# Mixing products of two key groups issued together in every second step of attention

## What was changed

The mix is taken out of the inner loop. After the second half of every odd step, the mixes of the group before and of this group are issued one behind the other. The mix that stood behind the last head goes.

```diff
                         if left >= d:
                             maxima(layer, *ahead[d], k, [i])
-                        if i == 0:
-                            if g >= 1:
-                                mix(layer, it, u, g - 1)
-                            elif not first:
-                                mix(layer, it if u else it - 1, (u - 1) % NBUF, GROUPS - 1)
-                            if g == 5 and left >= 1:
-                                shift(layer, *ahead[1])
+                        if i == 0 and g == 5 and left >= 1:
+                            shift(layer, *ahead[1])
+                    if g % 2:
+
+                        mix(layer, it, u, g - 1)
+                        mix(layer, it, u, g)
                     if g == 2 and not first:
                         total(H * layer + head - 1)
...
                     for u in range(NBUF):
                         attend(layer, it, u)
-                mix(layer, H // NBUF - 1, NBUF - 1, GROUPS - 1)
                 total(H * layer + H - 1)
```

## The computation

```python
q = (query @ Wq).reshape(b, nq, H, HD).transpose(0, 2, 1, 3)   # nq = 256, H = 16, HD = 16
k = (key @ Wk).reshape(b, nk, H, HD).transpose(0, 2, 1, 3)     # nk = 4096
v = (value @ Wv).reshape(b, nk, H, HD).transpose(0, 2, 1, 3)
attn = jnp.einsum('bhqd,bhkd->bhqk', q, k) * SCALE
attn = jax.nn.softmax(attn, axis=-1)
x = jnp.einsum('bhqk,bhkd->bhqd', attn, v)
x = x.transpose(0, 2, 1, 3).reshape(b, nq, H * HD)
return x @ Wo + bo
```

## Where the time went without the edit

| | |
|---|---|
| median of 3 runs | 799.32 us (798.65 to 802.48) |
| span of the profiled execution | 796.1 us |
| TensorE matmul busy | 701.9 us (88%) |
| VectorE busy | 539.3 us (68%) |
| ScalarE busy | 429.5 us (54%) |

### Profiler output for the unedited kernel

One profiled execution on the slowest core, in us unless ns is written; L12 is line 12 of the kernel. 1 busy time (PEld: TensorE's weight loads), 2 busy tenths in 40 slices (PEclk: granted clock), 3 DMA queues, 4 the chain that ended last, 5 costly groups with the idle time before them and its releaser, 6 DMA issues.

```text
span 796.1 us, 14476 instructions
## 1 busy us (share of the span) xinstructions
PE 701.9 (88%) x5281; PEld 408.5 (51%) x5281; DVE 539.3 (68%) x836; ACT 429.5 (54%) x776; POOL 63.7 (8%) x84
## 2 busy tenths in 40 slices
PE   5989983359999999998687899999999987669998
PEld 4878870024444444443465244444444434369997
DVE  5847652528888888871357788888888715467885
ACT  4434540037777777776133376777777753326653
POOL 2212120000000000000000000000000041210000
PEclk9999995559999999999698799999999987869999
DMA  5486572101121211464100011212111020022440
GB/s 191 150 201 205 148 246 69 66 16 50 62 63 63 65 56 67 112 151 146 62 32 0 1 55 62 67 59 64 61 64 51 2 80 0 1 80 81 158 158 14
DMA packets 45146, 65.27 MB, mean 82 GB/s; under 512 B 11168, under 2 KB 36392, under 8 KB 42024
## 3 DMA queue, kind: packets, MB, share of 16 engines
q1 hardware_dynamic: 45096, 64.60, 26.1%
HBM read 51.28 MB, written 13.24 MB: 81 GB/s over the span
## 4 chain that ended last, share of the span: by engine, by line
PE 78%; DVE 7%; SPq 5%; DMA 5%; ACT 3%; issue 2%; POOL 0%; DVEq 0%; ACTq 0%
PE psum L1263 76%; SPq L448 4%; DMA arena<-ones_bf 2%; DVE mx L968 2%; DMA arena<-in_ctx 2%; PE psum L1282 1%; ACT pbuf L668 1%; DMA k_parts<-arena 1%; DVE pbuf L1095 1%; PE psum L1314 1%; DMA q_parts<-qsp 1%; DVE rs L859 0%; DVE x L1052 0%; SPq L405 0%; POOL arena L568 0%
## 5 line engine op out<-in xcount | busy, mean ns | idle before, releaser
L968 DVE TENSOR_REDUCE mx<-psum 128x1 f32<-128x1024 f32 x256 | 312.0, 1224 | 102.1 <-PE psum L1263 99.9
L668 ACT ACTIVATE pbuf<-psum 128x512 f32<-128x512 f32 x512 | 284.6, 596 | 164.8 <-PE psum L1263 164.2
L1263 PE MATMUL psum<-arena,qst 96*128 96x512 bf16 x512 | 199.4, 399 | 21.5 <-DMA arena<-k_parts 17.1
L1263 PE MATMUL psum<-qst,arena 98*128 98x256 bf16 (+1 forms) x1024 | 199.4, 279 | 18.2 <-DMA arena<-ones_bf 16.9
L1263 PE MATMUL psum<-pbuf,vst 128*17 128x256 f32 x2048 | 162.0, 388 | 0.3
L1263 PEld LDWEIGHTS psum<-qst,arena 98*128 98x128 bf16 x1024 | 79.3, 101 | 151.9 <-ACT pbuf L668 92.1
L1263 PEld LDWEIGHTS psum<-pbuf,vst 128*17 128x17 f32 x2048 | 34.0, 95 | 80.7 <-issue 68.3
L1263 PEld LDWEIGHTS psum<-arena,qst 96*128 (+1 forms) x512 | 48.9, 99 | 41.4 <-issue 15.9
L554 POOL COPY vst<-values 128x512 f32<-128x512 f32 (+1 forms) x32 | 20.5, 644 | 496.9 <-PE psum L1263 494.3
L638 ACT ACTIVATE arena<-psum,zero_col 128x512 bf16<-128x512 f32 x16 | 11.0, 688 | 39.8 <-PE psum L1263 39.8
L1263 PE MATMUL psum<-x_hi,expert_hi 128*128 128x256 f32 x144 | 30.6, 295 | 0.1
(11 more groups left out here) (196 smaller groups left out, 905.6 us busy)
## 6 DMA issues: line engine op xcount, KB each, us to landing
k_parts<-arena SPq DMA_DIRECT2D x16, 768.0 KB, 4.3
arena<-k_parts SPq DMA_DIRECT2D x32, 384.0 KB
arena<-k_parts SPq DMA_DIRECT2D x32, 256.0 KB
arena<-in_ctx SPq DMA_DIRECT2D x8, 512.0 KB, 5.2
arena<-k_parts SPq DMA_DIRECT2D x32, 128.0 KB
expert_raw<-in_L_ffn_gate_w SPq DMA_DIRECT2D x4, 512.0 KB, 3.6
expert_raw<-in_L_ffn_up_w SPq DMA_DIRECT2D x4, 512.0 KB, 4.5
expert_raw<-in_L_ffn_down_w SPq DMA_DIRECT2D x4, 512.0 KB, 5.6
```

Of the source, the lines that this page charges most:

```text
L668: nc.scalar.activation(pbuf[:, g % NBUF, n % 2 * BANK:(n % 2 + 1) * BANK], bank(n % 2), ACT.Exp, scale=SCALE).then_inc(probs, 1)
L968: nc.vector.tensor_reduce(mx[:, u % 2, k:k + 1], psum[:, b:b + 2, :].rearrange("p b n -> p (b n)"), AX.X, ALU.max).then_inc(max_part, 1)
L1263: return nc.tensor.matmul(o, lhsT, rhs, start=start, stop=stop, **k)
```

## A guess before measuring

TensorE was taken to set the pace; saved switches stood against scores waiting for ScalarE. Four pairs of 3.10 us plus 0.29 (copy) and 0.22 (total, shift) made a head 12.9 against 12.76, +5 us over 32 heads: 805 us, 796 to 818.

## Timing with the edit

The kernel now needs 1.7% more time.

| | before | after |
|---|---|---|
| median | 798.99 us (793.85 to 802.48, 4 runs) | 809.56 us (808.07 to 812.33, 4 runs) |
| ratio | | 1.0169, 95% interval 1.0128 to 1.0211 |
| span of the profiled execution | 796.1 us | 806.8 us |
| first osb copy to last, first attention | 186.16 us (185.37 to 371.53) | 194.08 us (180.90 to 374.98) |
| the same, second attention | 186.17 us (462.08 to 648.25) | 194.23 us (466.03 to 660.26) |

The kernel got slower by 1.3 to 2.1%. The osb copy comes once per head, so the distance from one copy to the next is the length of a head. From the first copy to the last it grew by 7.9 us in one layer and 8.1 in the other, 16.0 us together. The spans differ by only 10.7 us, because what lies outside these two stretches took 423.8 us in the one profiled execution and 418.5 in the other.

What follows compares the result with a forecast made beforehand.

Steps and rivals of the forecast that it cites:

- TensorE sets the pace before, ScalarE has slack: Attention steps before the change: TensorE works through 1.54 us without a long pause, ScalarE has 0.42 us free in each.
- Two mixes in a row save one entry and one exit: TensorE's switches around mixes: 0.22 us saved per two steps if the second's weight loads hide, 28 us over all heads.
- The fourth score waits for the second exponential: Four scores through two banks: the fourth can start at 1.59 us, not 1.30, so a pair takes 3.10 against 3.08.
- the 0.43 us from a score to its exponential: Delay from a score's start to its exponential's start, 306.64 to 307.07, used in the fourth score's 1.59 us.
- The copy between two exponentials costs 0.29 us per head: ScalarE's osb copy, once per head, puts off the second exponential by some 0.29 of its 0.37 us, and the fourth score.
- Total and shift half hide in the new waits: Total and shift, 0.48 us per head, were to half hide in the scores' new waits, leaving 0.22.
- All 32 heads grow alike: Attention heads: each goes from 12.76 us to 12.9, and 32 heads give +5 us.
- The strongest way to the other side: Scores wait less than reckoned, only saved switches count, at half size: about 790 us; chance given for faster was 0.14.

## Afterwards

### Why the prediction was right, and where its terms were too small

The main cause of the slowdown is that the change puts four score products one behind the other, with only a short maxima piece after each, and with two score banks the third and fourth wait for ScalarE's exponentials of the first two. These waits cost more than the saved switches between product kinds give: a pair of steps took 3.12 us outside the loops and 3.19 inside, where it had taken 3.08, and the pair in which ScalarE's copy stands between two exponentials took 3.38 and 3.46. A head grew from 12.77 us to 13.06 outside the loops and 13.30 inside. With exponentials of half the width under the same paired mixes it fell to 12.22 and 12.44 us, while the same exponentials left the kernel before at 12.77. With the mixes still in pairs, but placed between two pairs of scores (and ScalarE's copy moved), a head was 12.12 to 12.3 us and the kernel 781.62 us, against 799.76 for the kernel before in the same session; with the copy moved alone a head was 12.79 and 13.01. So outside the loops nearly all the growth came with the copy's place in the new order, and inside them about half.

The forecast was 805 us, a slowdown by 5 to 6 us; measured were 809.56, and a ratio whose interval means 10 to 17 us. The direction came from the right mechanism, but the sum gave less than a third of what the heads grew by (5 of 16.0 us); the width of the range covered the rest. Point by point:

- **TensorE sets the pace before, ScalarE has slack.** Right: with exponentials of half the width the kernel before took 793.81 us beside 794.49, and its regular heads kept their 12.77 us. The exception are the last two heads of each layer, which fell from 11.11 and 9.09 us to 10.36 and 8.50.
- **Two mixes in a row save one entry and one exit, 0.22 us per pair of steps, if the second mix's weights load in the shadow of the first.** They do: two mixes last 0.99 us up to the next score, one lasts 0.56, so the second costs 0.43, its own work. The Trainium skill, "TensorEngine Tiling (Array Packing)", section Tiling Modes, says that changing the tiling mode, not just the tile, drains TensorE. The mix uses four column tiles and the scores the whole array, and the trace agrees so far: the 0.12 us behind a mix is paid once for two mixes, and so is the 0.10 ahead of it. That the drain is all of it, no run here shows.
- **The fourth score waits for the second exponential; a pair of steps takes 3.10 us.** Right as a mechanism and, outside the loops, in size: first exponentials of successive pairs come 3.12 us apart (335.98 and 339.10). Inside the loops it was 3.19 us (scores at 309.10 and 312.29). The term that was too small is the 0.43 us from a score to its exponential: behind a mix, inside a loop, it is 0.51 in three of the four pairs of a head (309.10 to 309.61). Three times 0.08 is the 0.24 us by which a head inside is longer than one outside. Before the change, the score behind a mix was one whose exponential waits for the score alone; now it is one whose exponential waits for an old mix as well. With ScalarE waiting for the old mix first and for the score second, the loop heads came to 13.06 us, but the others to 13.25.
- **The copy between two exponentials costs 0.29 us per head.** Right: the two pairs with and without it were 3.38 and 3.12 us outside the loops, 3.46 and 3.19 inside. Moved behind the second exponential, the copy gave back 0.27 to 0.28 us per head, and the kernel came to 801.21 us, 0.6 to 1.2% above the kernel before.
- **Total and shift half hide in the new waits and leave 0.22 us.** Right in kind, somewhat too small. Outside the loops the pair with the total took 3.21 us and the pair with the shift 3.35 against 3.12 without either, so 0.32 is left. Inside them it is 3.20 and 3.44 against 3.19, so 0.26. Most of it is the shift's, which stands between the third and the fourth score.
- **All 32 heads grow alike, by 0.14 us.** This is the step that was mis-sized. Heads outside the loops grew by 0.30, because each of the four pairs took 3.12 us at the least and not 3.10, and total and shift left 0.32 and not 0.22. Heads inside grew by 0.53, for the late first exponentials besides. The last two heads of each layer, in which the maxima run out, grew by 0.95 and 1.17 us (11.11 to 12.06 and 9.09 to 10.26): with less of TensorE's own work between the scores, the wait for ScalarE is longer still, and with exponentials of half the width under the paired mixes they took 10.90 and 8.77 us. These four heads make 4.2 of the 16.0 us.
- **The strongest way to the other side**, that the scores wait less and the kernel ends at 790 us, didn't happen. It took another order of the products to get there: 781.62 us with the paired mixes between the scores.

That the measured difference, 10.6 us between the medians, is less than the 16.0 us of the heads fits the scatter of the rest of the kernel (414.7 to 423.8 us outside the two attention stretches). VectorE as a cause is excluded: with reductions of 0.69 us in place of 1.22 the heads kept their 13.06 and 13.29 us.

### What to carry to other kernels

Before merging products of one kind to save switches, write down the order of all products over one period and check, for each one, how much time TensorE's own work puts between its start and the start of the last product that used the same PSUM bank. That must be at least as long as three things together: from that product's start to the start of the instruction that empties the bank, the emptying itself, and the handover back (here 0.43 + 0.60 + 0.05 us for one exponential, 1.6 us where two run one behind the other). The block that is merged is itself good spacing: put it between the products that need time, not behind them. And read how long the engine that empties the banks is free per period, then ask where in the period that lies: ScalarE's 0.42 us per step were of no use once they had become one pause of 0.9 to 1.0 us behind the last score.

### What the runs showed of the hardware that had not been expected

- An exponential that waits for two semaphores, the one for its buffer long fulfilled, started 0.51 us after its score inside a loop, with a wait value worked out from the loop register, and 0.43 us in heads outside, with constants. One of the four places in a loop head is an exception: in the pair with the total it was 0.43 too (302.46 to 302.89). With the waits in the other order it was 0.49 outside the loops and 0.43 inside, and the loop heads became as short as the others had been. Why the place in the head, the constants and the order matter stays open. The Trainium skill, "Perfetto Trace Analysis", section Identifying Dependency Chains, says that an instruction which waits on several engines may have semaphore instructions of its own put ahead of it. That would fit a late start that shows only where ScalarE stood idle; no run here separates its parts.
- Two f32 mixes of four column tiles each (16 matmul records) ran in 0.99 us, of which the second mix took 0.43. A lone mix took 0.56 us up to the next score at a granted clock of 1.00, and 0.99 at one of 0.50; the difference, again 0.43, is what scales with the clock. So no weight load of the second mix could be seen in the time.
